# The add of the rotary embedding: GpSimd or VectorE, in a cross-attention and FFN block

## What was changed

The add of all ten rotary products is taken out of GpSimd's program and put into VectorE's, right behind the three products, which it waits for. The wait for the transposes that read a buffer of `rot` two products earlier moves along, to the front of the products. TensorE waits for `rot_ok` as before.

```diff
-            def rotate(r):
-                pool.wait_ge(rope_mul, r + 1)
-                if r >= 2:
-                    pool.wait_ge(tq_full, r)
-                nc.gpsimd.tensor_tensor(rot[:, r % 2], t1[:, r % 2], t2[:, r % 2], ALU.add).then_inc(rot_ok, 1)
-
...
-            rotate(0)
-            rotate(1)
-            rotate(2)
             for s in range(NG):
                 softmax(s)
-                if s == 0:
-                    rotate(3)
-                if s + 2 < NG:
-                    rotate(NTH_ROPE["q", s + 2])
...
                 if r >= 2:
-                    dve.wait_ge(rot_ok, r - 1)
+
+                    dve.wait_ge(tq_full, r)
                 q = projected(*ROPES[r])[:].rearrange("p (h d) -> p h d", h=GH)
                 a, b = (v[:, r % 2].rearrange("p (h d) -> p h d", h=GH) for v in (t1, t2))
                 tt(a, q, cos, ALU.mult)
                 tt(b[:, :, 0:HALF], q[:, :, HALF:D], msin, ALU.mult)
                 tt(b[:, :, HALF:D], q[:, :, 0:HALF], sin, ALU.mult).then_inc(rope_mul, 1)
+                dve.wait_ge(rope_mul, r + 1)
+                tt(rot[:, r % 2], t1[:, r % 2], t2[:, r % 2], ALU.add).then_inc(rot_ok, 1)
```

## The computation

```python
# x, ctx: (16, 64, 512); 32 query heads, 8 key heads, D = 128
def attention(query, context):
    q, k, v = query @ Wq, context @ Wk, context @ Wv      # split into heads
    q = q * cos + rotate_half(q) * sin                    # rotary embedding
    k = k * cos + rotate_half(k) * sin
    scores = where(mask == 0, -1e9, q @ k.T / sqrt(D))
    return (softmax(scores) @ v) @ Wo
def ffn(x):
    gate, up = split((x @ U1) @ V1 + b1)
    return ((silu(gate) * up) @ U2) @ V2 + b2
x = x + attention(layernorm(x), ctx)
x = x + ffn(layernorm(x))
```

## The kernel as it stood

| | |
|---|---|
| time, median of 3 runs | 115.77 us (115.58 to 116.45) |
| the profiled execution: time, span of its slowest core | 117.11 us, 115.3 us |
| spans of the eight cores | 112.3 to 115.3 us |
| busy: TensorE, VectorE, ScalarE, GpSimd | 102.0, 82.8, 65.7, 26.9 us |
| busy of VectorE in low parts `wl` (33) | 42.0 us |
| busy of GpSimd in rotary adds (10) | 17.1 us |
| chain that ended last: VectorE, TensorE, DMA, ScalarE | 38%, 24%, 12%, 7% |

### Its profile

One profiled execution on the slowest core, in us unless ns is written; L12 is line 12 of the kernel. 1 busy time (PEld: TensorE's weight loads), 2 busy tenths in 40 slices (PEclk: granted clock), 3 DMA queues, 4 the chain that ended last, 5 costly groups with the idle time before them and its releaser, 6 DMA issues.

```text
span 115.3 us, 1603 instructions; the slowest of 8 cores (112.3 to 115.3 us)
## 1 busy us (share of the span) xinstructions
PE 102.0 (89%) x519; PEld 74.4 (65%) x519; DVE 82.8 (72%) x145; ACT 65.7 (57%) x159; POOL 26.9 (23%) x28
## 2 busy tenths in 40 slices
PE   6997599888979998996999997998999998589980
PEld 6942235275647866755767766785778787489950
DVE  0317019807999999999999999999899446742522
ACT  5205051337876649498495893995997261743520
POOL 3130005740390706043061250250202000400000
PEclk9999999999999999999999999999999999985999
DMA  2996999999999999998008939918989600000002
GB/s 51 192 271 176 367 372 316 328 321 301 367 335 341 333 344 313 333 347 307 34 0 242 384 117 247 418 48 242 304 224 384 229 0 0 0 6 0 0 0 91
DMA packets 6615, 25.02 MB, mean 217 GB/s; under 512 B 1104, under 2 KB 1584, under 8 KB 4432
## 3 DMA queue, kind: packets, MB, share of 16 engines
q1 hardware_dynamic: 6416, 24.80, 66.4%
q0 software_dynamic: 48, 0.13, 0.5%
q10 hardware_dynamic: 144, 0.00, 0.1%
HBM read 24.67 MB, written 0.26 MB: 216 GB/s over the span
## 4 chain that ended last, share of the span: by engine, by line
DVE 38%; PE 24%; DMA 12%; SPq 9%; issue 7%; ACT 7%; DVEq 0%; ACTq 0%
DVE wl L418 17%; DMA raw<-wk_d 12%; PE YB L608 9%; DVE t L418 9%; SPq L211 8%; ACT probs L348 5%; PE QB L608 2%; PE OB L776 2%; DVE sm L502 2%; DVE rmax L504 2%; DVE ol L418 2%; PE QB L783 2%; PE OB L673 2%; DVE y L418 1%; DVE vl L418 1%
## 5 line engine op out<-in xcount | busy, mean ns | idle before, releaser
L418 DVE TENSOR_TENSOR wl<-raw,wh 128x1024 fp32r<-128x1024 f32 (+1 forms) x33 | 42.0, 1299 | 4.1 <-ACT wh L279 4.1
L279 ACT ACTIVATE wh<-raw 128x1024 fp32r<-128x1024 f32 (+1 forms) x33 | 29.9, 933 | 7.8 <-DMA raw<-first_d 3.0
L245 POOL TENSOR_TENSOR rot<-t 128x512 f32<-128x512 f32 x10 | 17.1, 1706 | 13.6 <-DVE t L418 13.6
L348 ACT ACTIVATE probs<-sm,rmax 128x64 f32<-128x64 f32 x32 | 10.7, 336 | 10.9 <-DVE rmax L504 10.9
L255 POOL TENSOR_TENSOR probs<-probs,rinv 128x256 f32<-128x256 f32 x8 | 4.9, 613 | 33.7 <-DVE rinv L509 33.7
L608 PE MATMUL QB<-wh,xh 128*128 128x512 f32 x24 | 10.8, 449 | 1.9 <-DVE wl L418 1.9
L418 DVE TENSOR_TENSOR t<-QB,rope 128x256 f32<-128x256 f32 (+1 forms) x24 | 10.7, 501 | 0.6 <-PE QB L608 0.6
L608 PE MATMUL YB<-wh,oh 128*128 128x512 f32 x23 | 11.1, 481 | 0.0
L649 PEld LDWEIGHTS SB<-kT,qT 128*128 128x128 f32 x64 | 8.1, 191 | 3.6 <-ACT qT L279 3.0
L608 PE MATMUL QB<-wh,xl 128*128 128x512 f32 x24 | 9.4, 393 | 0.0
L608 PE MATMUL QB<-wl,xh 128*128 128x512 f32 x24 | 9.4, 391 | 0.0
(11 more groups left out here) (124 smaller groups left out, 185.2 us busy)
## 6 DMA issues: line engine op xcount, KB each, us to landing
raw<-wo_d SPq DMA_DIRECT2D x8, 1024.0 KB, 8.5
raw<-wq_d SPq DMA_DIRECT2D x6, 1024.0 KB, 14.8
raw<-first_d SPq DMA_DIRECT2D x16, 256.0 KB, 9.9
v<-v_d SPq DMA_DIRECT2D x1, 1376.0 KB, 12.1
raw<-wk_d SPq DMA_DIRECT2D x1, 1024.0 KB, 13.3
raw<-wv_d SPq DMA_DIRECT2D x1, 1024.0 KB, 18.4
u<-u_d SPq DMA_DIRECT2D x1, 640.0 KB, 12.6
cf<-ctxT_d SPq DMA_DIRECT2D x1, 256.0 KB, 3.1
```

The costliest lines, as they stand in the source:

```text
L245: nc.gpsimd.tensor_tensor(rot[:, r % 2], t1[:, r % 2], t2[:, r % 2], ALU.add).then_inc(rot_ok, 1)
L279: return nc.scalar.activation(dst, src, ACT.Copy)
L348: ins = nc.scalar.activation(probs[:, g % 2, c], sm[:, c], ACT.Exp, bias=rmax[:, g % 2, n:n + 1], accum_out=rsum[:, g % 2, n:n + 1])
L418: return nc.vector.tensor_tensor(o, a, b, op)
```

## Forecast, written ahead of the run

VectorE was taken to bound the kernel from about 26 to 79 us. Eight adds costing 5.8 us, less 7.2 us of removed contention, gave -1.4 us and a forecast of 114.4 us, range 113.3 to 115.7.

## Measured

Run time went down by 0.83%.

With the change the kernel takes 115.55 us (median of 20 runs, the kernel before 116.64 in the same series). The ratio is 0.9917, with a 95% interval of 0.9888 to 0.9946: faster by 0.8%, about 1.0 us. (The ratio leaves out runs in which the cores of one die were slower at a lower clock, so it isn't the quotient of the medians.) The profiled execution took 115.75 us against 117.11, the span of its slowest core 113.9 against 115.3.

A forecast was written before the change was run, and what follows sets the result against it.

The forecast's parts named there:

- VectorE bounds the kernel from 26 to 79 us: Middle stretch: VectorE is 99% busy and carries most waits, so its gain or loss should reach the end nearly whole.
- An add of GpSimd takes about 1.08 us from the low parts: Middle stretch: VectorE's low parts, stretched while GpSimd adds run, should get back some 7.2 us from seven adds.
- An add on VectorE costs 0.72 us: Middle stretch: 0.68 for the add, waiting for its own products included in 0.72; eight adds cost 5.8 us.
- The slower outcome that was priced: VectorE's adds: self-wait of 0.4 us instead of 0.12, eight adds cost 8.0, time about 116.6 us; slower by over 1%: 0.09.
- The first two adds lie ahead of an idle of 3.5 us: Start: the first two adds precede VectorE's idle while weights arrive, so they are free and cost nothing.
- The sum, 1.4 us: Whole kernel: 5.8 us added on VectorE less 7.2 us of removed contention, so 1.4 us faster.
- faster by over 1%: Whole kernel: the case that the change makes it faster by over 1%, chance 0.52.
- that of within 1%: Whole kernel: the case that the time changes by no more than 1%, chance 0.39.

## Looking back

### Why the prediction was right about the middle and wrong about the start

The main cause of the gain: GpSimd's rotary adds stood in the way of VectorE's low parts. Without them the low parts take 7.2 us less (24 full-size ones from 1496 to 1230 ns in the mean, 9 half-size ones from 773 to 684), and VectorE pays 0.73 us for each of the eight adds that lie in its bound stretch, 5.8 us. The stretch from the first to the eighth row maximum became 1.3 us shorter on all eight cores. What the profiles show of the smaller gain at the end, 1.0 us by the ratio of 0.9917: the first two adds (of the first key and the first query unit) lie on the path in the start now. The first row maximum came 0.34 us later behind the weight in the mean over the cores, and 0.45 later in a second profile of the same kernel. These are single executions, so that the numbers fit (1.3 less 0.34 to 0.45) is not a proof of the size.

- *VectorE bounds the kernel from 26 to 79 us, so what it gains there reaches the end.* Right for what follows (VectorE is 99% busy from 29 us on; from 26 to 29 it is 2.21 of 3 us). From the eighth row maximum to the residual add of the attention it is 8.85 us before and after, and from there to VectorE's last output 17.33 and 17.34 on cores at the full clock. Nothing of the 1.3 was lost there. The loss lies ahead of the first row maximum, as far as the profiles show it.
- *An add of GpSimd takes about 1.08 us from the low parts, seven such adds 7.2 us.* Right in the sum, 7.2 us; the seven places lost 0.84 to 1.10 us each. With the change whole and eight adds put on GpSimd besides that nobody waits for, the same stretch grew by 5.7 us on the three cores that ran it at the full clock, and the kernel took 121.8 us in its one execution; so it is GpSimd's work at that time, and not the place where the sums (`rot`) are made. The Trainium skill, page "SBUF — State Buffer", section "Who interferes with whom", says that a VectorE instruction with two inputs in SBUF contends with a GpSimd instruction that reads SBUF, and that whichever is issued first blocks the other. The traces agree: a low part that starts during an add waits for it (2.30 us instead of 1.22, and with the one ahead of it 2.90 instead of 1.82), an add that starts during a full-size low part takes 2.19 us instead of 1.28, and the products, whose one input lies in PSUM, take 1.34 us beside GpSimd's work and without it.
- *An add on VectorE costs 0.72 us, with the wait for its own products; eight make 5.8 us.* Right: 0.73. The slower outcome that was priced, a longer wait for the products, didn't come about.
- *The first two adds lie ahead of an idle of 3.5 us in which VectorE waits for weights, and are free.* This step failed: the two adds were put at nothing, but they lengthen a chain that leads to the first masked scores by 0.81 us. The idle is there, and it did end with the arrival of a weight, but on most cores only just. Beside the weight runs a second chain of nearly the same length: the low part of the second query unit, its product, the transposes, the copy of the queries, and a high part behind that copy in ScalarE's program. Where this chain ends last, it takes 9.00 us from the first key products to the first row maximum with both adds on GpSimd, and 9.81 with both on VectorE; the key unit's add makes only 0.09 of that, as VectorE waited there for TensorE anyway. An estimate from the profile before gives the chain less than 0.3 us of room on five of eight cores and none on a sixth; the 3.5 us were read on the core on which the weight came latest (25.67 us, 1.16 of room). With the adds the chain overtook the weight on most cores: with the weight there at the same time (24.86 and 24.87 us on core 4) the first row maximum came at 28.61 instead of 28.17 us. What that costs the whole kernel is less certain. With just these two adds moved to VectorE the kernel became slower, at a ratio of 1.0077 (1.0038 to 1.0117), but 0.42 us of it lies in the middle stretch and is unexplained. With just these two left on GpSimd the ratio was 0.9875 (0.9818 to 0.9931) and, once more, 0.9908 (0.9865 to 0.9951); the change whole had 0.9942 (0.9904 to 0.9979) on the first of these occasions. So moving only eight adds gained 1.25% and 0.9%, about the 1.2% that was forecast, within intervals that overlap with that of the change whole.
- *The sum, 1.4 us, and faster by over 1% as the likeliest case.* The sum was 1.4 where 1.0 was measured, in part at least because of the step above, and the case was that of within 1%. The time forecast, 114.4 us, was also counted from the first three runs before (115.77), and the longer series of before has a median of 116.64; so the time of after, 115.55, says less than the ratio.

Three things stay open. One is how much the two adds cost the whole kernel: it is 0.34 and 0.45 us by the start in two profiles, 0.5 us by the medians of one chip, and 0.1 us by the median spans of that chip's cores at the full clock. The second is why those spans show a gain of only 0.8 to 1.1 us with just eight adds moved, where the middle stretch is 1.3 shorter. The third is two idles of VectorE of about 0.3 us, one ahead of the products in the kernel with just these two adds moved, and one ahead of the output in that with just the query unit's add left on GpSimd, for which the profile names no cause.

### What to carry to other kernels

Price an operation that moves between GpSimd and VectorE by what it costs its neighbours, not by its own time off the critical path: here an add that was nowhere in the chain cost up to 1.1 us of VectorE's time, more than the 0.73 it cost when VectorE did it. An idle stretch in front of an engine is free for new work only if everything that follows has slack as well: look for the second chain that ends in the same instruction, on several cores, before a cost is set to zero. Here an idle of 3.5 us, read on one core, stood against less than 0.3 us of room on most of the others. When a change moves ten alike pieces, treat those outside the steady loop by themselves.

### What was not expected of the hardware

After the change VectorE and TensorE are almost level in the middle: from 53.7 us on the chain of the slowest core goes through TensorE, and the shares of the whole turn round. The page, part 4, after:

```profile
PE 56%; DVE 24%; DMA 7%; issue 5%; ACT 4%; SPq 1%; DVEq 0%; ACTq 0%
```

From this one would expect little of a further gain on VectorE alone; no run here tries it.

The FFN tail is longer where TensorE's granted clock falls, before and after alike. These are the windows of core 4 and of core 6 before, 100 to 105 us (busy time of TensorE, its weight loads, VectorE, ScalarE, GpSimd; granted clock; DMA):

```profile
100.00:105.00 5.00, 4.55 (x41) 4.41 (x40) 2.39 (x7) 2.82 (x9) 0.00 (x0) 1.00 0.01 3
```
```profile
100.00:105.00 5.00, 5.00 (x33) 5.00 (x32) 1.94 (x6) 2.27 (x7) 0.00 (x0) 0.66 0.00 0
```

At a mean granted clock of 0.66 in this window (1.00 is 2.4 GHz; it stood at 0.5 from 100.4 to 103.8 us) core 6 takes 18.95 us from the residual add to the last output of VectorE, core 4 at 1.00 takes 17.33. TensorE had been busy for 2.96 us of the 5 before that on core 6, and 3.41 on core 4, both at full clock. So one core of eight with the lower clock there sets the time by 1.6 us, more than the change is worth. It fell on two cores (6 and 7) in the profile before and on six in that after. Cores 0 to 3 before had a third length, 17.88 to 18.10 us, at a mean clock of 0.81 to 0.85 from 105 to 110 us. This is why the two spans must be compared by stretches.
